# Which of two sweeps walks a sub-block against its grain

## The edit

The upward sweep's copy writes each 8 by 8 sub-block with i and j exchanged, so that a sub-block in `up` stands transposed in DRAM. The rightward sweep, the only reader of `up`, then finds the floats of one column side by side. `step_view` takes a flag `slow` in place of the axis: true fixes the first index of the sub-block, false the second. Downward sweep (true, as before) and leftward sweep (false, as before) keep their views. No instruction is added, removed or moved on any engine: their order on TensorE, VectorE, ScalarE, GpSimd and SyncE is the same row for row, and the DMAs move the same bytes in the same pieces.

```diff
-def step_view(tile, axis, r, b0, nb):
+def step_view(tile, slow, r, b0, nb):
     v = tile.rearrange("p (k q b i j) -> p k q b i j", k=NB, q=2, b=B, i=HALF)
     v = v[:, :, r % 2, b0:b0 + nb]
-    v = v[:, :, :, r // 2, :] if axis == "h" else v[:, :, :, :, r // 2]
+    v = v[:, :, :, r // 2, :] if slow else v[:, :, :, :, r // 2]
     return v.rearrange("p k b j -> p b k j")
...
-    sw.add(dve, BLK * n + r, r, c, step_view(ins[k][:, :], axis, r, 2 * c, 2),
+    sw.add(dve, BLK * n + r, r, c, step_view(ins[k][:, :], True, r, 2 * c, 2),
...
-    nc.scalar.copy(step_view(outs[k][:, :], axis, BLK - 1 - r, 0, B), row).then_inc(placed, 1)
+    nc.scalar.copy(step_view(outs[k][:, :], False, BLK - 1 - r, 0, B), row).then_inc(placed, 1)
```

## The program it belongs to

```python
def step(w, b):
    def f(carry, inp):
        nxt = inp + _conv1d(carry, w, b)
        return (nxt, nxt)
    return f
xs = jnp.moveaxis(x, 2, 0)
d0 = xs[0]
_, d_rest = jax.lax.scan(step(down_w, down_b), d0, xs[1:])          # rows downward
D = jnp.concatenate([d0[None], d_rest], 0)
...
U = jnp.concatenate([u0[None], u_rest], 0)[::-1]                    # rows upward
ws = jnp.moveaxis(jnp.moveaxis(U, 0, 2), 3, 0)
r0 = ws[0]
_, r_rest = jax.lax.scan(step(right_w, right_b), r0, ws[1:])        # columns rightward
...
return jnp.moveaxis(L, 0, 3)                                        # after columns leftward
```

## Baseline

| what | value |
|---|---|
| time, median of 3 runs | 13144.71 us (13124.85 to 13150.98) |
| span of the profiled execution | 13144.2 us |
| TensorE matmul busy, share of the span | 11157.8 us, 85% |
| VectorE busy | 8880.5 us, 68% |
| GpSimd busy | 5287.2 us, 40% |
| ScalarE busy | 2972.7 us, 23% |

### Profiler output for the unedited kernel

One profiled execution on the slowest core, in us unless ns is written; L12 is line 12 of the kernel. 1 busy time (PEld: TensorE's weight loads), 2 busy tenths in 40 slices (PEclk: granted clock), 3 DMA queues, 4 the chain that ended last, 5 costly groups with the idle time before them and its releaser, 6 DMA issues. The chain is left out here.

```text
span 13144.2 us, 246996 instructions
## 1 busy us (share of the span) xinstructions
PE 11157.8 (85%) x81544; PEld 10207.3 (78%) x81544; DVE 8880.5 (68%) x21283; ACT 2972.7 (23%) x3144; POOL 5287.2 (40%) x5685
## 2 busy tenths in 40 slices
PE   0999998999898989877598989966649999898989
PEld 0999998666698977666598977756549999898974
DVE  5444443222487989865597879955549989898974
ACT  0222222222212200033211210034432222222210
POOL 0666664333344433344344433333334444343420
PEclk9999998999999999988799999977769999999999
DMA  9666665999765656588765656579975555454559
GB/s 171 135 136 135 138 138 107 194 195 193 155 173 148 180 135 134 119 163 156 138 172 145 171 143 134 129 146 187 187 135 107 99 110 111 98 112 94 116 166 360
DMA packets 1975011, 1959.91 MB, mean 149 GB/s; under 512 B 1222908, under 2 KB 1862948, under 8 KB 1900324
## 3 DMA queue, kind: packets, MB, share of 16 engines
q1 hardware_dynamic: 1873700, 1847.67, 61.7%
q0 software_dynamic: 100352, 100.67, 5.7%
HBM read 806.96 MB, written 604.77 MB: 107 GB/s over the span
## 5 line engine op out<-in xcount | busy, mean ns | idle before, releaser
L568 ACT COPY lt_out<-lt_state 96x512 f32<-96x512 f32 x512 | 616.6, 1204 | 2817.6 <-DVE lt_state L270 2817.3
L758 POOL TENSOR_TENSOR gf_own_low<-gf_sums,gf_own_high 96x2080 fp32r<-96x2080 f32 x128 | 609.9, 4765 | 1539.5 <-ACT gf_own_high L727 1539.5
L238 PE MATMUL lt_sum<-lt_high,lt_w_high 96*96 96x256 f32 (+1 forms) x3072 | 608.1, 311 | 653.6 <-DVE lt_high L269 594.5
L295 POOL TENSOR_TENSOR lt_low<-lt_state,lt_high 96x256 fp32r<-96x256 f32 (+1 forms) x1024 | 673.9, 666 | 1155.9 <-DVE lt_state L270 1154.2
L238 PEld LDWEIGHTS lt_sum<-lt_high,lt_w_high 96*96 96x96 f32 (+1 forms) x3072 | 468.9, 185 | 672.0 <-DVE lt_high L269 610.9
L1254 PE MATMUL gf_four<-gf_own_high,l_w_hid_high 96*128 96x256 f32 x3072 | 883.7, 288 | 108.6 <-DMA gf_next_low<-gf_own_low 108.6
L295 POOL TENSOR_TENSOR rt_low<-rt_out,rt_high 96x128 fp32r<-96x128 f32 x1024 | 529.8, 517 | 993.1 <-DVE rt_out L270 993.1
L1254 PE MATMUL gf_four<-gf_next_high,l_w_hid_low 96*128 96x256 f32 x3072 | 874.0, 285 | 0.0
L1254 PE MATMUL gf_four<-gf_next_low,l_w_hid_high 96*128 96x256 f32 x3072 | 873.0, 284 | 0.0
L1254 PE MATMUL gf_four<-gf_own_low,l_w_hid_high 96*128 96x256 f32 x3072 | 873.0, 284 | 0.0
L1254 PE MATMUL gf_four<-gf_own_high,l_w_hid_low 96*128 96x256 f32 x3072 | 871.8, 284 | 0.0
(11 more groups left out here) (225 smaller groups left out, 36195.1 us busy)
## 6 DMA issues: line engine op xcount, KB each, us to landing
qk_next_high<-qk_own_high SPq DMA_DIRECT2D x256, 389.8 KB, 5.2
qk_next_low<-qk_own_low SPq DMA_DIRECT2D x256, 389.8 KB, 5.2
gf_next_high<-gf_own_high SPq DMA_DIRECT2D x256, 389.8 KB, 5.4
gf_next_low<-gf_own_low SPq DMA_DIRECT2D x256, 389.8 KB, 5.5
dn_in<-x SPq DMA_DIRECT2D x32, 3072.0 KB
down<-dn_out SPq DMA_DIRECT2D x32, 3072.0 KB, 14.2
up_in<-down SPq DMA_DIRECT2D x32, 3072.0 KB
up<-up_out SPq DMA_DIRECT2D x32, 3072.0 KB
```

Source lines behind the costliest of these rows:

```text
L238: mm = self.nc.tensor.matmul(self.sums[c][r % 2][0:C2, 0:2 * PAIRS], w[0:kk, s, :], s_[0:kk, prev, 2 * c:2 * c + 2, s:s + PAIRS], start=(n ...
L295: self.nc.gpsimd.tensor_tensor(self.low[0:C2, r % RING, 2 * c:2 * c + nb, 1:1 + PAIRS], state[:, 0:nb], self.high[0:C2, r % RING, 2 * c:2 ...
L568: nc.scalar.copy(step_view(outs[k][:, :], axis, BLK - 1 - r, 0, B), row).then_inc(placed, 1)
L758: g.tensor_tensor(self.parts["own", "low"][u % SLOTS][:, :, :], rows, self.parts["own", "high"][u % SLOTS][:, :, :], ALU.subtract).then_in ...
```

## On the chip

The kernel now needs 2.6% less time.

The change makes the kernel faster: 12802.53 us (median of 4 runs, 12778.61 to 12810.0) against 13137.88 us (4 runs, 13124.85 to 13150.98). The ratio is 0.9738, with a 95% interval from 0.9724 to 0.9752. The forecast was 12801. The profiled execution took 12807.38 us, with a span of 12805.5.

The account below looks back on a forecast made before the run. The prediction took rt to be bound by VectorE and up by TensorE. With rt running like up, 13144.2 - 344.3 (rt, both layers) + 1.2 (last copies) = 12801.1, so 12801 us, range 12760 to 12862.

Parts of the forecast that it names:

- Additions in rt at dn's price: VectorE's two additions in rt fall from 620 and 638 ns to dn's 421 and 410, 427 ns less per chain step.
- the view is not the cause: Rival: rt's additions are slow for another reason, such as tiles filled by narrower DMAs; nothing gained, 13145 us; chance 0.02.
- TensorE takes over: In rt VectorE's step would drop to 1.007 us, below TensorE's 1.094, so TensorE becomes the limit as in up.
- no room on TensorE: Rival: TensorE's matmul busy time in rt, 646.72 of 700 us, is a floor, leaving 7.6%; 13031 us; chance 0.02.
- Only 89 us of VectorE's 437 are not gained: In rt 0.087 us of each step's saving, 89 us in all, is lost because TensorE becomes the limit.
- The copy is hidden: ScalarE's copy in up, 1204 instead of 621 ns, hides behind matmuls except the last: 0.58 us per layer, 1.2 in all.
- the rival in which the copy sets up's pace: Rival: from 2.19 us per copy ScalarE sets up's line; slower than before from 2.86 us; 13216 at 3.0 us; chance 0.01.
- The loads keep up: rt's loads take 30.5 us against 35.0 per block, leaving 4.5 us of cover, so no cost; late loads had chance 0.04.
- Each sweep keeps its own loop turns: rt takes up's length in its own layer, 562.2 and 590.0 us, because no instruction is added or moved.
- The 34.6 us above: Upper bound: rt of layer 1 gets dn's loop turns and takes dn's 596.8 us, not 562.2.
- all these loops would stall alike: By the skill's instruction-fetch rule alone, every sweep's loop stalls at its turns and the sum is 34.6 us higher.

Follow-up runs that it names:

- reading alone: Changed kernel with up's copy put back to its old view, rt keeping the new one, so sub-blocks come transposed; median 12800.94 us (4 runs), ratio 0.9738.
- the layout before the last one: Changed kernel with VectorE memsets at the start of dn, up and lt in both layers, moving all eight loops; 12804.72 us (5 runs).
- the fitted kernel: Changed kernel with VectorE memsets (186, 70, 63 in layer 1; 58, 70, 65 in layer 2) ahead of dn, up and lt; 12804.72 us.
- the six-matmul kernels: Three of nine matmuls per chain step left out in rt: on the changed kernel 12775.26 us, on the kernel before 13148.09 us (one run each).

## Afterwards

### Why the prediction was right

**Additions in rt at dn's price.** Right: 421 and 410 ns. The cause is the view on the reading side alone, and the rival "the view is not the cause" is out: reading alone has the ratio of the whole change, and rt's four loads per block are the same in all these kernels.

**TensorE takes over.** Right, shown twice: TensorE is busy 499.87 of 500 us after, and with six matmuls the step gets shorter. By the rival "no room on TensorE", matmul busy time of 646.72 in 700 us was a floor; the same 4608 matmuls now pass in 563.70 us, so it was not. The Trainium skill's rule ("Perfetto Trace Analysis", section "Identifying the Most-Contended Engine") agrees with this trace: weight loads were busy 76% of rt inside, which gave a time near 12785, 18 us from the measured one.

**Only 89 us of VectorE's 437 are not gained.** The size stands, but the floor behind it was too low. 1.007 us was VectorE's own work in a step; the chain through GpSimd's rest needs 1.068. So 0.024 us per step, and not 0.087, comes back when TensorE has six matmuls and not nine. The forecast didn't hang on this, since TensorE's 1.094 lies above either.

**The copy is hidden.** Right. It measured 1225 ns (1204 forecast) and cost nothing in layer 1. In layer 2 up's first to last addition is 594.5 us against 590.0, and VectorE waits 3.4 us longer for the copy, which the forecast had at nothing; but that difference is not clear of what this phase varies. ScalarE idles about 0.96 us in each line, so the rival in which the copy sets up's pace was far away.

**The loads keep up.** Right in outcome, with a cover of about 2.6 us in place of 4.5.

**Each sweep keeps its own loop turns.** This term was mis-sized: rt of layer 2 took 601.6 us and not 590.0. The change moves no instruction, and so the place of the loop is the same as before; what changed is what a stall costs. Before, 7 of them showed, with 19.7 us; in the faster sweep 12 show, with 32.0, and TensorE's lower clock behind them adds to the step that TensorE now sets. Why 12 and not 7 is not shown. The likely reason, argued only, is that the slower VectorE had still been at its additions when the second fetch came in. That a stall depends on the place is shown: moving the loop removes it in rt of layer 2 (609.3 and 608.7 us) and creates it in rt of layer 1 (638.0). Two bounds of the forecast were misread. The 34.6 us above took dn's length as a matter of loop turns, but in dn of layer 1 before VectorE waits 9.6 us without a named releaser and, after its first addition, 11.6 us for ScalarE's normalisation. And "all these loops would stall alike" does not follow from a rule on fetches: whether a loop needs one depends on where it lies, as the experiments show.

The profiled span, 12805.5 us, lies 4.4 us above the sum. rt of layer 1 came out 1.2 us shorter than forecast, rt of layer 2 11.6 longer and up of layer 2 4.5 longer; the phases that the change doesn't touch are together 10.0 us shorter (ahead of dn 3470.0 to 3463.8, dn 649.8 to 645.3 and 644.9 to 646.6, lt 998.6 to 999.3, from lt of layer 2 to the end 4549.3 to 4547.6). These make 4.9 us. So the sum was hit more closely than its terms, by luck: the 10 us that offset the loop turns lie within what single executions vary.

### What to carry to other kernels

Where two sweeps run the same instructions and one is slower, compare their rows by line: the price of a view stands in the sweep that has it already, on the reading and on the writing side. Here the strided access had to stand on the writing or on the reading side; put it on the engine that has idle time in each step (here ScalarE, about 0.96 us per line left) and not on the one that sets the pace. Before summing such a gain, find the engine that takes over: its rate is read from a sweep that it already limits, and its busy time inside the slow sweep is no floor. When a loop's turns stall with no releaser named, moving the loop in its engine's program can be worth as much as a kernel change: here (12802.53 - 12717.96) / 12802.53 = 0.66% of the time. It is lost as easily: the layout before the last one gave back in up what it had gained in rt.

### What was not expected of the hardware

**A loop's cost depends on where it stands in the engine's program.** A turn of a VectorE loop of 326 or 356 instructions has by its position no stall, one of about 3 us, or two: 32.0 / 6 = 5.3 us per turn in rt of layer 2, (53.0 + 18.0) / 6 = 11.8 in up of layer 2 of the fitted kernel. The lower clock behind a stall comes on top. The positions that stalled repeat with 128 instructions, not with the 256 of the Trainium skill's page ("Runtime: NRT & Kernel Launch", "Instruction fetch mechanics"). Its other sentence, that a taken branch out of the held pages waits for a fetch, agrees with the packets of the instruction queue in layer 2 and their absence in layer 1. A second instruction queue, q8, does have packets of 16 KB (453 with 7.42 MB in the whole execution); which engine it serves is not shown. Open is why a piece begins near position 88 (modulo 128) in layer 1 and near 102 in layer 2; by the second theory the places with and without stalls leave 85 to 95 and 96 to 113. dn keeps some 2.5 us per turn in which VectorE waits for ScalarE's normalisation; that was not tried.

**The granted clock stayed at its lower level through a whole sweep.** Two windows of the six-matmul kernels, the one on the changed kernel first, then the one on the kernel before:

```profile
4753.00:4763.00 10.00, 9.29 (x59) 7.18 (x60) 9.65 (x30) 0.00 (x0) 4.97 (x11) 1.00 0.02 5
```

```profile
4763.00:4783.00 20.00, 20.00 (x88) 17.93 (x87) 19.48 (x45) 0.00 (x0) 7.59 (x15) 0.50 0.00 0
```

Both had idled at 0.50 ahead of rt. The first rose to 1.00 within some 10 us of work; the second stayed at 0.50, the 1.2 GHz level, until the end of rt, with TensorE busy 698.43 of 700 us by the profile, waiting included (239 ns for a matmul, where close ones take 211). In rt of layer 2 it is 0.50 throughout as well. What kept it down is open; in the windows of whole sweeps with nine matmuls that are shown here the mean is 0.93 or more.
